# Pairs of maxima on four row groups, and the transposes, copies and products around them in another order

**Trace summary.** One profiled execution on the slowest core, in us unless ns is written; L12 is line 12 of the kernel. 1 busy time (PEld: TensorE's weight loads), 2 busy tenths in 40 slices (PEclk: granted clock), 3 DMA queues, 4 the chain that ended last, 5 costly groups with the idle time before them and its releaser, 6 DMA issues.

```text
span 151.9 us, 4970 instructions
## 1 busy us (share of the span) xinstructions
PE 125.8 (83%) x2156; PEld 92.8 (61%) x2156; DVE 101.9 (67%) x188; ACT 82.7 (54%) x124; POOL 32.5 (21%) x65
## 2 busy tenths in 40 slices
PE   7777897920899989995999899949999898967692
PEld 7566556820677646783776467836864457846581
DVE  0569899868329993479389934940699706983692
ACT  3599696750251557946415579542262769934110
POOL 8760600046000000064540000031500000027400
PEclk9999999996599999999999999995999999999998
DMA  4998500282733004268240030680400112935932
GB/s 130 302 320 303 155 11 0 76 155 52 143 54 91 4 0 78 65 127 102 52 143 6 0 69 4 125 87 0 132 11 6 36 37 43 161 76 107 117 129 69
DMA packets 32353, 13.59 MB, mean 89 GB/s; under 512 B 26948, under 2 KB 31976, under 8 KB 32232
## 3 DMA queue, kind: packets, MB, share of 16 engines
q1 hardware_dynamic: 30892, 11.90, 38.7%
q10 hardware_dynamic: 1440, 1.38, 3.1%
HBM read 6.19 MB, written 1.05 MB: 48 GB/s over the span
## 4 chain that ended last, share of the span: by engine, by line
PE 33%; DVE 26%; DMA 13%; SPq 10%; issue 8%; ACT 7%; POOL 1%; ACTq 0%; DVEq 0%
DMA gloT<-glo 9%; DVE mx L781 8%; PE ring L1093 6%; DVE rden L820 5%; PE acc L1169 4%; PE acc L1196 4%; DVE glo L814 3%; SPq L285 3%; SPq L291 3%; DMA wvu_r<-in_L_attn_Wv_up 3%; PE ring L1040 2%; PE ring L1169 2%; PE ring L1025 2%; PE acc L1188 2%; SPq L293 2%
## 5 line engine op out<-in xcount | busy, mean ns | idle before, releaser
L781 DVE TENSOR_REDUCE mx<-ring 128x8 f32<-128x1024 f32 x16 | 19.2, 1217 | 0.5 <-PE ring L1084 0.4
L503 ACT ACTIVATE E<-ring,un 128x1024 f32<-128x1024 f32 x16 | 17.0, 1112 | 1.9 <-PE ring L1138 1.3
L1169 PE MATMUL acc<-prT,ghT 128*128 128x256 f16 x48 | 11.5, 283 | 5.8 <-DMA gloT<-glo 5.8
L534 ACT ACTIVATE yhT<-y 128x256 f16<-128x256 f32 x8 | 3.3, 410 | 17.0 <-DVE y L825 17.0
L1025 PE MATMUL ring<-xhT,wqT 128*128 128x256 f16 x64 | 11.0, 287 | 1.5 <-DVE wqT L648 0.8
L814 DVE SCALAR_TENSOR_TENSOR glo<-gl,gam_r,gh 128x1024 f16<-128x1024 f32 x8 | 10.2, 1284 | 3.1 <-ACT gh L490 3.0
L1169 PE MATMUL acc<-prT,gloT 128*128 128x256 f16 x48 | 11.5, 284 | 0.0
L373 POOL TENSOR_SCALAR veh<-mvh 128x2 f32<-128x2 f32 x4 | 1.2, 308 | 47.8 <-DVE mvh L808 47.7
L474 ACT ACTIVATE gl<-ring,a 128x1024 f32<-128x1024 f32 x8 | 8.9, 1114 | 3.7 <-PE ring L1093 3.7
L1093 PE MATMUL ring<-fcT,xhT 128*128 128x512 f16 x32 | 9.5, 380 | 1.4 <-DVE mx L781 1.4
L347 POOL TENSOR_SCALAR ve<-mv 128x2 f32<-128x2 f32 x4 | 1.8, 456 | 40.0 <-DVE mv L717 40.0
(11 more groups left out here) (209 smaller groups left out, 369.6 us busy)
## 6 DMA issues: line engine op xcount, KB each, us to landing
wfc_r<-in_L_ffn_w_fc SPq DMA_DIRECT2D x1, 1024.0 KB, 7.5
wpr_r<-in_L_ffn_w_proj SPq DMA_DIRECT2D x1, 1024.0 KB, 8.9
xres<-in_L_attn_x SPq DMA_DIRECT2D x4, 256.0 KB, 2.8
bias<-in_c_bias SPq DMA_DIRECT2D x1, 825.0 KB
xin<-in_L_attn_x ACTq DMA_DIRECT2D x3, 256.0 KB, 3.4
out<-ob SPq DMA_DIRECT2D x3, 256.0 KB, 3.2
xin<-in_L_attn_x SPq DMA_DIRECT2D x1, 256.0 KB, 3.5
wq_r<-in_L_attn_Wq ACTq DMA_DIRECT2D x1, 256.0 KB, 4.0
```

The source lines that it names most:

```text
L503: nc.scalar.activation(E[:, 2 * gp:2 * gp + 2, 2 * tp:2 * tp + 2, :].rearrange("p g t q -> p g (t q)"), slot("p2", b, r)[:], ACT.Exp, scal ...
L781: nc.vector.tensor_reduce(out=mx[:, i, 8 * gp:8 * gp + 8], in_=slot("f_p1", f, r)[:].rearrange("p a (t k) -> p (a t) k", t=NT), axis=AX.X, ...
L1169: last = nc.tensor.matmul(o.rearrange("p (c n) -> p c n", n=P), src[:, i, k, :], prT[:, :, k, :], start=((i == 0 or b == B - 1) and k == 0 ...
```

**Timings so far.**

| what | value |
|---|---|
| time, median of 3 runs | 153.37 us (152.3 to 153.66) |
| profiled execution: its time, its span | 153.69 us, 151.9 us |
| TensorE busy, matmuls | 125.8 us, 2156 |
| DVE / ACT / POOL busy | 101.9 / 82.7 / 32.5 us |
| mean granted TensorE clock | 0.964 of 2.4 GHz |

**Computes.**

```
q = xn Wq';  latent = xn Wkv_down' (64 wide);  k = latent Wk_up';  v = latent Wv_up'      16 heads of 16
att = softmax over (q k' / 4) where  j <= i and (j >= i - 63 or j < 4);   y = att v;   attention = y Wo'
h = gelu(bitlinear(xn, w_fc))  (1024 wide);   ffn = bitlinear(h, w_proj)
bitlinear(x, w) = layer_norm(x) times the ternary weights: sign(round(w / mean|w|)) mean|w|
```

**Change tried.**

- Maxima rounds run as two pairs (`window_maxima_paired`), each taking two ring tiles at once; FFN tile 0 stands between the pairs, values(b, 1) behind the first.
- The rows of a batch are turned by one transpose for each half (512 columns) in place of two of 256, into a layout [tile][channel block]; readers of xhT and xlT follow (not shown: `first_rows_high`, `first_rows_low`, `transposed_rows`, `latents`, `q_products`).
- In round 0 the rows of batch 1 are made (ACT, DVE) and turned (SP) ahead of the first ternary weights.
- SP turns both high hidden halves before the low ones. ACT makes `hidden_high(b, 1)` before the table load and `attended(b)` only after two exponentials of the next round; DVE makes `hidden_low(a, 0)` before the latents.
- In round 3 both second products of batch 2 go to a ring tile, before score round 3; the values there wait for `attended`, not for that product's copy. `hidden_high(3, 1)` comes before the copies.
- DVE makes both low parts of y before maxima 2.

```diff
@@ -120,8 +120,8 @@
         xn = sb("xn", [P, TT_, C], fp32)
...
         xl = sb("xl", [P, TT_, C], fp16)
-        xhT = sb("xhT", [P, 3, CC, T], fp16)
-        xlT = sb("xlT", [P, 3, CC, T], fp16)
+        xhT = sb("xhT", [P, 3, TT_, CC, P], fp16)
+        xlT = sb("xlT", [P, 3, TT_, CC, P], fp16)
         lat = sb("lat", [P, T], fp16)
@@ -186,7 +186,7 @@
...
         mm_k = stage("mm_k", 1); mm_v = stage("mm_v", 1)
-        xh_ok = stage("xh_ok", 1); xl_ok = stage("xl_ok", 1); xT_ok = stage("xT_ok", 2 * TT_ * 16)
+        xh_ok = stage("xh_ok", 1); xl_ok = stage("xl_ok", 1); xT_ok = stage("xT_ok", 2 * 16)
         lath_ok = stage("lath_ok", 2); latl_ok = stage("latl_ok", 2); qh_ok = stage("qh_ok", 1); q_ok = stage("q_ok", 1)
@@ -238,16 +238,17 @@
         for r in range(4):
...
         for b in range(B):
-            f = b + 1
+            f, a = b + 1, b - 1
             ORDER += [("lat", f, 0, [(latl_ok, f, 2)])] if 0 < b and f < B else []
...
             else:
-                ORDER += score_slots(b, range(4)) + (projection_slots(f) if f < B else [])
+                ORDER += score_slots(b, range(3)) + ([("F2", a, 0, [(ffn_ok, a, TT_)])] if f == B else []) + score_slots(b, (3,))
+                ORDER += projection_slots(f) if f < B else []
             if f < B:
-                ORDER += maxima_slot(f, 0) + maxima_slot(f, 1) + maxima_slot(f, 2)
-                ORDER += fc_slot(b, 0) + maxima_slot(f, 3) + fc_slot(b, 1)
+                ORDER += maxima_slot(f, 0) + maxima_slot(f, 1)
+                ORDER += fc_slot(b, 0) + maxima_slot(f, 2) + maxima_slot(f, 3) + fc_slot(b, 1)
                 ORDER += fc_slot(f, 0) + fc_slot(f, 1) if f == B - 1 else []
@@ -281,14 +282,15 @@
                 wait(sp, fc, n - 3)
...
                     wait(sp, ok, n - 1)
-                    for i in range(TT_):
-                        sp.dma_start_transpose(dst[:, n % 3, :, i * P:(i + 1) * P], src[:, i, :]).then_inc(xT_ok[0], 16)
-
-            def hidden_turned(b, i):
+                    sp.dma_start_transpose(dst[:, n % 3].rearrange("p i c n -> p (i c) n"), flat(src)).then_inc(xT_ok[0], 16)
+
+            def hidden_high_turned(b, i):
...
                 sp.dma_start_transpose(ghT[:, i], gh[:, i, :]).then_inc(gT_ok[i][0], 16)
+
+            def hidden_low_turned(b, i):
                 wait(sp, glo_ok, b, i + 1)
@@ -302,17 +304,20 @@
...
                 if b:
-                    hidden_turned(b - 1, 0)
-                    hidden_turned(b - 1, 1)
+                    hidden_high_turned(b - 1, 0)
+                    hidden_high_turned(b - 1, 1)
+                    hidden_low_turned(b - 1, 0)
+                    hidden_low_turned(b - 1, 1)
                 else:
+                    rows_turned(1)
                     first_turned()
-                    rows_turned(1)
                     second_turned()
...
                 if b == B - 1:
-                    hidden_turned(b, 0)
-                    hidden_turned(b, 1)
+                    for i in range(TT_):
+                        hidden_high_turned(b, i)
+                        hidden_low_turned(b, i)
                 wait(sp, xa_ok, b - 1)
...
@@ -539,7 +544,8 @@
                 wait(act, a2_ok, b)
...
                     wait(act, xa_ok, b - 1)
-                nc.scalar.activation(ffn[:, i, :], acc[:, i * C:(i + 1) * C], ACT.Copy, scale=a2[:, i:i + 1]).then_inc(ffn_ok[0], 1)
+                src = slot("F2", b)[:, i, 0:C] if b == B - 2 else acc[:, i * C:(i + 1) * C]
+                nc.scalar.activation(ffn[:, i, :], src, ACT.Copy, scale=a2[:, i:i + 1]).then_inc(ffn_ok[0], 1)
@@ -573,11 +579,13 @@
                     next_rows(b + 2)
...
                     latents_high(f)
+                if b == 0:
+                    rows_high(1)
                 sink_exponentials(b)
                 exponentials(b, 0)
-                if b == 0:
-                    rows_high(1)
                 exponentials(b, 1)
+                if b:
+                    attended(a)
                 if 0 < b and f < B:
@@ -586,6 +594,8 @@
                 if f == B:
...
                 exponentials(b, 3)
+                if f == B:
+                    hidden_high(b, 1)
                 if b:
@@ -602,14 +612,12 @@
                     hidden(b, 0)
...
                     hidden(b, 1)
+                    hidden_high(b, 1)
                     if f == B - 1:
...
                     table_ahead(b, ACT.Exp)
-                    attended(b)
-                    hidden_high(b, 1)
                 else:
-                    hidden_high(b, 1)
                     attended_high(b, 0)
...
@@ -875,23 +883,23 @@
                 f, a = b + 1, b - 1
...
                 if b:
+                    hidden_low(a, 0)
                     if f < B:
                         latents_low(f)
-                    hidden_low(a, 0)
+                    hidden_low(a, 1)
                     if b + 2 < B:
                         row_stats(b + 2)
-                    hidden_low(a, 1)
+                    hidden_stats(a, 0)
                     if b + 2 < B:
                         row_norm(b + 2)
-                    hidden_stats(a, 0)
                     hidden_stats(a, 1)
...
                     weight_means(0)
+                    rows_low(1)
                     first_ternary()
-                    rows_low(1)
                     weight_means(1)
@@ -910,8 +918,8 @@
                     maxima(f, 1)
...
                     attended_low(b, 0)
+                    attended_low(b, 1)
                     maxima(f, 2)
-                    attended_low(b, 1)
                     maxima(f, 3)
...
@@ -1085,12 +1093,26 @@
                                                     start=False, stop=True, skip_group_check=True)
...
+            def window_maxima_paired(f, i):
+
+                pair = (take("f_p1", f, 2 * i), take("f_p1", f, 2 * i + 1))
+                for s in pair:
+                    for a in range(2):
+                        nc.tensor.matmul(s[:, a, :].rearrange("p (t k) -> p t k", t=NT), idb[:],
+                                         (mask0, mask1)[i][:].unsqueeze(1).to_broadcast([P, NT, P]), start=True, stop=False, skip_group_check=True)
+                for t in range(NT):
+                    for q0, n, k0 in (((0, P, 0),), ((P, BLK, BLK), (P + BLK, BLK, P)))[i]:
+                        for g in range(G):
+                            last = nc.tensor.matmul(pair[g // 2][q0 % P:q0 % P + n, g % 2, P * t:P * t + P], Q[32 * g:32 * g + 32, f % 2, t, q0:q0 + n],
+                                                    KH[32 * g:32 * g + 32, t, k0:k0 + P], start=False, stop=True, skip_group_check=True)
+                last.then_inc(s1[0], 2)
+
             def fc_tile(b, i):
...
                     for m, (c, src) in enumerate([(c, src) for src in (xhT, xlT) for c in range(CC)]):
-                        last = nc.tensor.matmul(s[:, n, :].rearrange("p (k n) -> p k n", n=P), src[:, b % 3, c, i * P:(i + 1) * P], fcT[:, 4 * n:4 * n + 4, c, :],
+                        last = nc.tensor.matmul(s[:, n, :].rearrange("p (k n) -> p k n", n=P), src[:, b % 3, i, c, :], fcT[:, 4 * n:4 * n + 4, c, :],
                                                 start=(m == 0), stop=(m == 2 * CC - 1))
@@ -1162,12 +1184,12 @@
             def second_product(b, i, o):
...
                 pe.wait_ge(prT_ok, 16)
-                if b + 1 < B and i == 0:
+                if b + 2 < B and i == 0:
                     wait(pe, att_ok, b)
...
                         last = nc.tensor.matmul(o.rearrange("p (c n) -> p c n", n=P), src[:, i, k, :], prT[:, :, k, :],
-                                                start=((i == 0 or b == B - 1) and k == 0 and src is ghT),
+                                                start=((i == 0 or b + 2 >= B) and k == 0 and src is ghT),
                                                 stop=(k == FC - 1 and src is gloT), skip_group_check=True)
@@ -1180,7 +1202,8 @@
                     wait(pe, vs_ok, b)
...
                     wait(pe, exs, b)
-                    wait(pe, ffn_ok, b - 1)
+                    wait(pe, att_ok, b - 1)
+                    wait(pe, ffn_ok, min(b - 1, B - 3))
                     if b + 1 < B:
@@ -1254,10 +1277,10 @@
                     window_scores(b, 1)
...
                     if b:
-                        second_product(a, 0, acc[:, 0:C])
+                        bank = take("F2", a)
+                        for i in range(TT_):
+                            second_product(a, i, bank[:, i, 0:C])
                     window_scores(b, 3)
-                    if b:
-                        second_product(a, 1, acc[:, C:2 * C])
                     if b == 0:
@@ -1265,12 +1288,10 @@
                     k_products(f)
...
                     v_products(f)
-                    window_maxima(f, 0)
-                    window_maxima(f, 1)
+                    window_maxima_paired(f, 0)
                     values(b, 1)
-                    window_maxima(f, 2)
```

(14 more changed lines are left out.)

**Outcome.** The edit saved 7.4% of the run time.

The changed kernel takes **142.36 us** (median of 4 runs, 140.63 to 142.71); the kernel before, run beside it, 153.51 us (152.3 to 154.25). The ratio is 0.926, 95% interval 0.916 to 0.935. The forecast was 140.5 us, range 138.0 to 145.0. The profiled execution took 142.71 us.

The account below looks back on a forecast made before the run. TensorE was busiest (83%) but idled at waits, with VectorE setting the pace in the maxima stretch. 4.05 + 2.65 + 4.3 + 2.6 - 0.4 = 13.2 us off the profiled 153.69 gave 140.5 us, range 138.0 to 145.0.

Parts of the forecast that it names:

- batch 0: Turning batch 1's rows first in round 0: 5.75 us gained less 1.7 for half clock, so 4.05 us.
- Key products start at 37.8: Round 0, keys of batch 1 on TensorE: they start at 37.8 against 43.58 before, 5.75 us sooner.
- 3.4 us at half speed cost 1.7 us of work: Behind TensorE's 3 us idle ahead of batch 1's keys the clock falls to half, costing 1.7 us.
- rival 1: The clock holds in round 0 despite the 3 us idle: 1.7 us more gained, 138.8 us; chance 0.17.
- Either end of the landing is hidden: Batch 1's turned low rows land at 31.1 or 33.3; neither matters, since the keys' low latents come later anyway.
- Batch 1, 2.65 us: Hidden tile turned earlier: TensorE's 1.95 us wait goes, latents start sooner and the hand-over gives 0.15; 2.65 us.
- Batch 2, 4.3 us: Hidden tile turned earlier: waits of 1.95 + 0.37 + 0.30 us go, and 1.7 us of half clock too.
- Last batch, 2.6 us: Second products go to a ring bank ahead of score 3; waits of 1.42 and 1.02 us go: 2.6 us.
- nameless stall: Last batch: TensorE's unexplained 1.44 us stand; if it recurs the end is 2.45 us sooner, without it 3.0.
- The residual load, "close": Last batch: the load of the residual and the store before the last come close to setting the end, about 0.5 us.
- Pairs, 0: Paired maxima save 0.35 us of TensorE a pair, but VectorE sets the pace there, so 0; otherwise 2.1 us.
- GELU gate, -0.4: The second FFN tile's bank waits for the first GELU instead of the third maxima: 0.15 us in each of three batches.

Follow-up runs that it names:

- the repeat: The changed kernel itself, with nothing altered, measured and profiled again on the chip of three of the experiments: 141.56 us, 0.918 of the kernel before.

**Why the prediction was right, and where it was off.**

The direction, the range and the mechanism held. The profiled execution took 2.2 us more than forecast: batch 0 gave 1.63 us less, the start came 1.41 us later, which no term covers, and the other parts gave 0.83 us more. The median, 142.36 us, is 1.9 us off; most executions had the shorter half clock that the forecast had taken, and what three of them lost against the other three (142.4 against 140.6 us, with 140.5 forecast) is open.

- **"Key products start at 37.8".** Mis-sized. With the later start taken off they began at 39.94 - 1.41 = 38.53, 0.73 us late. The forecast let ACT make the high half as soon as the rows are normalized and forgot an instruction of its queue: the issue of the next load, 0.37 us, stands ahead. Moving it brought 0.4 us back. The rest lies in the hand-over: rows normalized at 26.32 and a copy of 0.63 us leave 0.15 us to the forecast's 27.1, where the traces have 0.50 and 0.52 us between the copy's end and the start of VectorE's low half.
- **"3.4 us at half speed cost 1.7 us of work".** Taking the fall was right, as against rival 1: none of the changed kernel's eight executions had a mean clock above 0.988. In the profiled one its length was the error. From the keys' start to the reciprocal PE took 46.47 - 39.94 = 6.53 us, against 47.48 - 43.58 = 3.90 before: 2.6 us, not 1.7, since half clock lasted until 45.1. With 0.73 late and 0.93 more, the shortfall of 1.63 us is split up (1.66; both are cut from the same interval, so that they add up proves nothing further). Filling the gap, an experiment on the clock alone, gave 2.5 to 2.9 us. Other runs of the same first part had half clock for 3.4 us only and lost 1.6, as forecast: the length differs from execution to execution. The Trainium skill's clock page ("TensorE: Matmul & The Clock Gate", section on HAM oscillation) has the next tile start cold after a long wait; the trace agrees at 3.60 us, and at the 2.25 us ahead of the latents in the kernel with early rows alone. The runs fix no length: in that same execution the clock stayed at 1.00 behind 2.15 us.
- **"Either end of the landing is hidden".** In the changed kernel no landing was waited for, so the late end was not met. The kernel with early rows alone shows what a late one does: a wait of 2.25 us with half clock behind it put the keys 1.3 us later, so it was not hidden there, and yet the first part was 3.6 us shorter than before, since the keys then ran at full clock. That the reciprocal did not suffer is luck, not the reason given.
- **Batch 1, 2.65 us.** Right: the old order costs 2.8 us there.
- **Batch 2, 4.3 us.** The number came true, the reason only in part. The waits are worth 2.5 us (the old order put back). The other 1.5 us is the half clock of the earlier trace rows: with the same rounds and an idle of 1.86 us it did not come (31.98 against 30.47). It was not peculiar to the profiled execution either. That one has two stretches of half clock, 6.8 and 3.4 us, and a mean clock of 0.964. Of the 21 other executions of before whose mean clock is on record, 15 had 0.964 to 0.966, two 0.955, and only four 0.977 or 0.978, which leaves room for the longer stretch alone; three of these four took 152.3 to 152.4 us, the median of all 21 is 153.8. A mean does not say where a stretch lay. But the forecast took as sure what came in most executions, and a chance would have been the better price.
- **Last batch, 2.6 us.** Measured 2.65, and 1.9 by the repeat. The new round alone gives 1.0 to 1.8 us, by which of the two executions it is compared with; it takes the wait of 1.02 us and most of the nameless stall (1.39 us with the old round, 0.49 with the new). The old hidden order costs 1.5 to 2.2 us there as well, and either sum is more than the gain, so the two edits overlap: either one alone leaves a wait on the chain. The prediction kept the stall as an open fork; why it is shorter stays open. The residual load, "close", did end the chain, for 0.5 to 1.3 us.
- **Pairs, 0.** Right: 0.07 us a round with all that goes with them. The Trainium skill's page "TensorEngine Tiling (Array Packing)" says under Performance Considerations that tiling does not speed up the reading of PSUM; the trace agrees, DVE's maxima read it here and took 19.2 us before and 19.0 after.
- **GELU gate, -0.4.** Wait of 1.2 us as forecast ("0.5 to 1.5"), cost too high: against single maxima with DVE's old order the round is 0.07 us shorter, not 0.15 longer. What the term missed is that the gate could be moved, by one step on ACT and one on DVE: 0.8 us a round.
- **Waits of 0.3 us or less for the turned low half in batches 0 to 2.** Right.

**What to carry to other kernels.**

Move work ahead only after reading every instruction that the queues issue at that point, DMA issues on a compute engine among them. When an early operand makes PE wait once for a later one, look whether that one can come earlier too: here the swap of two DVE steps gave 2.3 us, since it took the idle away and the half clock with it. A half-clock stretch in one profile is one draw. Compare its mean clock with that of the other executions before pricing it: here they said that the stretch in the kernel before was the usual case, and the long one in the changed kernel the rarer.

**What the runs showed of the hardware.**

- Behind the idle of 3.3 to 3.7 us ahead of batch 1's keys the clock was at half for 3.4 us in seven profiled executions and for 6.8 us in two, with the same work behind it.
- Idles of 1.55, 1.80, 1.86, 1.93, 2.15 and 2.23 us ahead of second products left the clock at 1.00; one of 1.95 us and one of 2.08 us there were followed by half clock, and one of 2.25 us ahead of latents ended in it. With idles near 2 us the length alone did not decide.
- A DMA issue on ACT holds the activation behind it for about 0.4 us.
- The last low transpose of 1024 columns landed after 3.33, 4.76 or 4.93 us in three kernels that issue it behind the same high one (the first of them has the residual's load out of the way), and the last residual load, where it is issued behind it, after 3.9 to 4.9 us. From batch 2's reciprocal to the end, five traces with the same last round lie between 39.40 and 40.19 us, and one, which waited for the slow transpose, at 40.90.
